# Index handling of the expert tiles on GpSimd: a row of columns by tile number in place of four pushed buffers

**Trace summary.** How to read it: one execution, slowest core, us unless ns; L and a number is a source line. 1 busy time by engine, 2 the same in 40 slices (tenths; PEclk the granted TensorE clock), 3 DMA queues, 4 the chain that set the end, 5 groups by cost and what they waited for, 6 DMA issues and landing times. The chain is left out here.

```text
span 1170.6 us, 23828 instructions
## 1 busy us (share of the span) xinstructions
PE 972.1 (83%) x7465; PEld 804.7 (69%) x7465; DVE 596.6 (51%) x1500; ACT 571.2 (49%) x1127; POOL 515.3 (44%) x732
## 2 busy tenths in 40 slices
PE   6857998998989999989730999999989999999930
PEld 1435676766666666757410899999989899998930
DVE  5545566667576666656241434453444443534324
ACT  2303556464555555555610655565555555655505
POOL 5141414353534352423224555556445655655523
PEclk9987999999999999999965899999899999999975
DMA  6082636363645544362513423333433232232236
GB/s 144 18 171 87 135 71 177 60 175 73 162 90 129 123 99 115 79 146 50 181 36 93 116 45 69 84 81 77 113 73 73 45 77 40 42 50 36 50 84 226
DMA packets 73206, 111.02 MB, mean 95 GB/s; under 512 B 10688, under 2 KB 56128, under 8 KB 69952
## 3 DMA queue, kind: packets, MB, share of 16 engines
q1 hardware_dynamic: 51696, 85.39, 28.7%
q0 software_dynamic: 17296, 20.79, 10.8%
q10 hardware_dynamic: 4160, 4.19, 1.1%
HBM read 67.29 MB, written 40.70 MB: 92 GB/s over the span
## 5 line engine op out<-in xcount | busy, mean ns | idle before, releaser
L842 DVE TENSOR_REDUCE mx<-sm 128x1 f32<-128x512 f32 (+2 forms) x384 | 180.3, 505 | 122.7 <-PE sm L1205 121.8
L689 ACT ACTIVATE probs<-st 128x512 f32<-128x512 f32 x320 | 187.5, 598 | 104.0 <-PE st L1218 90.5
L1660 ACT ACTIVATE hT<-ph,b_s 128x256 f32<-128x256 f32 x296 | 124.9, 476 | 142.6 <-PE ph L1595 142.6
L1609 PE MATMUL py<-w_hi,hT_hi 128*128 128x256 f32 x592 | 172.5, 291 | 22.2 <-issue 19.0
L1595 PE MATMUL ph<-xT_hi,w_hi 128*128 128x256 f32 x592 | 169.7, 287 | 1.0 <-DVE xT_lo L1707 1.0
L1595 PE MATMUL ph<-xT_lo,w_hi 128*128 128x256 f32 x592 | 169.2, 286 | 0.0
L1609 PE MATMUL py<-w_lo,hT_hi 128*128 128x256 f32 x592 | 169.0, 285 | 0.0
L1595 PE MATMUL ph<-xT_hi,w_lo 128*128 128x256 f32 x592 | 169.0, 285 | 0.0
L1609 PE MATMUL py<-w_hi,hT_lo 128*128 128x256 f32 x592 | 168.4, 284 | 0.0
L1728 DVE TENSOR_TENSOR hT_lo<-hT,hT_hi 128x512 fp32r<-128x512 f32 x148 | 101.2, 688 | 108.4 <-ACT hT_hi L1663 108.1
L1205 PE MATMUL sm<-ks,qs 112*128 112x512 f32 (+3 forms) x512 | 155.4, 371 | 0.0
(11 more groups left out here) (201 smaller groups left out, 1874.5 us busy)
## 6 DMA issues: line engine op xcount, KB each, us to landing
scratch_qk<-early SPq DMA_DIRECT2D x32, 512.0 KB, 2.8
early<-in_w SPq DMA_DIRECT2D x16, 1024.0 KB, 5.7
qs<-scratch_qk SPq DMA_DIRECT2D x32, 256.0 KB, 3.8
ks<-scratch_qk SPq DMA_DIRECT2D x32, 256.0 KB, 5.8
early<-in_x SPq DMA_DIRECT2D x8, 512.0 KB, 6.1
qs<-scratch_qk SPq DMA_DIRECT2D x32, 128.0 KB, 4.5
ks<-scratch_qk SPq DMA_DIRECT2D x32, 128.0 KB, 5.2
xb<-in_x SPq DMA_DIRECT2D x8, 512.0 KB, 6.9
```

Source lines behind the costliest of these rows:

```text
L689: nc.scalar.activation(probs[:, q, JOBS * (pair % 2) + j, :], st[n % ST_BANKS][:, :], ACT.Exp).then_inc(st_free, 1)
L842: ins = nc.vector.tensor_reduce(mx[:, 2 * pair + a, t:t + 1], bank[:, at:at + cols], AX.X, ALU.max)
L1609: ins = nc.tensor.matmul(py[h][:, 0:D], lhs[:, f, cols], rhs[e % 2][:, f, :], start=(f == 0 and n == 0), stop=(f == FC - 1 and n == 2))
L1660: nc.scalar.activation(hT[:, f, :], ph[i][:, f % 2, :], ACT.Relu, bias=b1_s[:, e, f:f + 1], scale=1.0).then_inc(h_ready, 1)
```

**Old kernel.**

| | us |
|---|---|
| median of 3 runs | 1169.3 (1167.89 to 1169.3) |
| the profiled execution's own time | 1172.39 |
| its span in the trace | 1170.6 |
| expert tiles in the span | about 628 to 1134 |

**Computes.**

```python
gate = einsum('bsd,de->bse', x, W_gate)
kth  = top_k(gate, 2)[0][..., -1:]
mask = softmax(where(gate >= kth, gate, -inf), axis=-1)
h    = relu(einsum('bsd,edh->bseh', x, W1) + b1)      # hidden size 1024
y    = einsum('bseh,ehd->bsed', h, W2) + b2
out  = (y * mask[..., None]).mean(axis=-2)
x    = layernorm(x + out)
```

**Change tried.** The four buffers go. The token numbers of every tile are kept in one row of columns, `taken` (128 x 2 columns for each tile number, 148 numbers, the first three being spare rows for the adds before any result exists). `take` writes a tile's two columns of numbers to `idx_g`, which the gather reads, and to `taken` at number k+3; `add` copies number k of `taken` to `idx_a`, which the scatter-add reads. The wait for `added` moves from ahead of the copies into `add`, ahead of the copy to `idx_a`, since only `idx_a` is still read by a scatter-add. A semaphore `add_step` orders the copy to `idx_a` and the scatter-add. The two additional rounds after the last tile lose their shifts.

```diff
-        idx = [sb(f"idx3{i}", [P, MH], I32) for i in range(LAG + 1)]
+        taken = sb("taken", [P, MH * (E * ET + ET + 1 + LAG)], I32)
+        idx_g = sb("idx_g", [P, MH], I32)
+        idx_a = sb("idx_a", [P, MH], I32)
...
-                nc.gpsimd.tensor_copy(idx[i][:, :], spare[:, :]).then_inc(idx_step, 1)
+                nc.gpsimd.tensor_copy(taken[:, MH * i:MH * (i + 1)], spare[:, :]).then_inc(idx_step, 1)
...
-            def shift(k, source):
-
-                for i in range(LAG, 0, -1):
-                    pool.wait_ge(idx_step, (LAG + 1) * k + 2 * LAG - i).then_inc(wait_apart, 1)
-                    nc.gpsimd.tensor_copy(idx[i][:, :], idx[i - 1][:, :]).then_inc(idx_step, 1)
-                pool.wait_ge(idx_step, (LAG + 1) * k + 2 * LAG).then_inc(wait_apart, 1)
-                nc.gpsimd.tensor_copy(idx[0][:, :], source).then_inc(idx_step, 1)
-                pool.wait_ge(idx_step, (LAG + 1) * k + 2 * LAG + 1).then_inc(wait_apart, 1)
+            def take(k, source):
+
+                nc.gpsimd.tensor_copy(idx_g[:, :], source).then_inc(idx_step, 1)
+                nc.gpsimd.tensor_copy(taken[:, bass.ds((k + LAG) * MH, MH)], source).then_inc(idx_step, 1)
+                pool.wait_ge(idx_step, 2 * k + LAG + 2).then_inc(wait_apart, 1)
...
-                                                 in_offset=bass.IndirectOffsetOnAxis(idx[0][:, h:h + 1], 0),
+                                                 in_offset=bass.IndirectOffsetOnAxis(idx_g[:, h:h + 1], 0),
...
             def add(k):
 
+                if not isinstance(k, int) or k:
+                    pool.wait_ge(added, ADDS * k).then_inc(wait_apart, 1)
+                nc.gpsimd.tensor_copy(idx_a[:, :], taken[:, bass.ds(k * MH, MH)]).then_inc(add_step, 1)
+                pool.wait_ge(add_step, k + 1).then_inc(wait_apart, 1)
                 pool.wait_ge(ys_ready, k + 1).then_inc(wait_apart, 1)
...
             def tile(k, source):
 
                 pool.wait_ge(px_ready, k + 1).then_inc(wait_apart, 1)
-                if not isinstance(k, int) or k:
-                    pool.wait_ge(added, ADDS * k).then_inc(wait_apart, 1)
-                shift(k, source)
+                take(k, source)
                 gather()
                 add(k)
...
             for more in range(1, LAG):
-                pool.wait_ge(added, ADDS * (end + more)).then_inc(wait_apart, 1)
-                shift(end + more, spare[:, :])
                 add(end + more)
```

More of the change, by code:

```diff
@@ L1466, in experts @@
             sem("w1_hi_ready"), sem("w2_hi_ready"), sem("w1_ready"), sem("w2_ready"))
-        idx_step, xg_in = sem("idx_step"), sem("xg_in")
+        add_step, idx_step, xg_in = sem("add_step"), sem("idx_step"), sem("xg_in")
         wait_apart = sem("wait_apart3")
@@ L1534, in gather @@
                     nc.gpsimd.indirect_dma_start(out=xg[:, h, :], out_offset=None, in_=rows,
-                                                 in_offset=bass.IndirectOffsetOnAxis(idx[0][:, h:h + 1], 0),
+                                                 in_offset=bass.IndirectOffsetOnAxis(idx_g[:, h:h + 1], 0),
                                                  bounds_check=T + SPARE - 1, oob_is_err=True).then_inc(xg_in, 16)
             def add(k):
+                if not isinstance(k, int) or k:
+                    pool.wait_ge(added, ADDS * k).then_inc(wait_apart, 1)
+                nc.gpsimd.tensor_copy(idx_a[:, :], taken[:, bass.ds(k * MH, MH)]).then_inc(add_step, 1)
+                pool.wait_ge(add_step, k + 1).then_inc(wait_apart, 1)
                 pool.wait_ge(ys_ready, k + 1).then_inc(wait_apart, 1)
                 for h in range(MH):
-                    nc.gpsimd.indirect_dma_start(out=acc, out_offset=bass.IndirectOffsetOnAxis(idx[LAG][:, h:h + 1], 0),
+                    nc.gpsimd.indirect_dma_start(out=acc, out_offset=bass.IndirectOffsetOnAxis(idx_a[:, h:h + 1], 0),
                                                  in_=ys[:, h, :], in_offset=None, bounds_check=T + SPARE - 1,
```

**Effect.** Change in run time: -0.96%.

The changed kernel takes 1157.78 us (median of 6 runs, 1155.48 to 1158.89); the kernel before, on the same chip, 1168.82 us (6 runs, 1162.74 to 1172.73). The ratio is 0.9904, 95% interval 0.9877 to 0.9930: 1% faster. The forecast was 1162.0 us, range 1157.5 to 1167.5. The profiled execution took 1158.89 us with a span of 1157.0 us, 13.6 less than before. The medians differ by less, 11.0 us: the profiled execution of the kernel before (1172.39 us) was one of its slower ones.

The account below looks back on a forecast made before the run. PE was taken as the bound by almost nothing (11.86 us a tile beside POOL's 11.90). 5.9 (gather) + 2.9 (start) - 1.5 (clock) = 7.3 us gained, from the median 1169.3 to 1162.0 us, range 1157.5 to 1167.5.

Parts of the forecast that it names:

- POOL's closed cycle: Expert tiles before the change: POOL runs from landed add to landed add in 11.90 us, beside PE's 11.86.
- The gather and what it gives back: Steady tiles: POOL's cycle falls to 8.8 us, the gather lands early, PE gets back 5.9 us (bounds 1.8 and 6.2).
- DVE's wait: DVE's wait for ys to be free, 54.3 us in all, goes too, but gains 0 on the path.
- The clean tiles are the same instructions with the gather early: Reason given for taking 5.9 us: late tiles should fall to the 11.86 us of tiles with data in time.
- Rival A: Late starts in tiles aren't the gather's; only booked waits return, 3.2 us gained, 1166.1 us; chance 0.10.
- The start: First gather issued at 635.3 instead of 638.13, 2.9 us earlier, all of it counting (bounds 1.4 and 3.2).
- rival B: Gather is blocked by DVE; the first waits out w_lo, so the start gives only 1.4 us: 1163.5 us; chance 0.05.
- PE's own branches: At 8 places (7 expert changes, last one's end) PE idles up to 3.4 us; the change leaves this.
- The clock: Lower granted clock after PE's idle gaps: one more paid, 1.5 us lost (bounds 4.5 lost to 3 gained).
- Copies: 37 tiles lose four POOL copies and gain three, under 3 us of slack per tile: 0 on the path.
- The end: Last scatter-add waits for the last ys; the copy to idx_a and the dropped shifts lie under that wait: 0.
- Rival D: POOL's new cycle becomes the bound, up to 15.1 us per tile; slower, 1173 us at 12.2; chance 0.06.

Follow-up runs that it names:

- padded kernel before: Kernel before the change with 32 unused bytes per partition added ahead of its index buffers: 1165.25 us, ratio 0.9949.
- late-gather run: Changed kernel with POOL waiting, ahead of the index copies, until DVE has written the tile's first hT_lo: 1252.41 us, ratio 1.0698.
- copies-kept run: Changed kernel with the chain of four index copies kept ahead of the gather, so only the wait is moved: 1157.87 us, ratio 0.9922.
- held load: Changed kernel with SP's first 1 MB reload of w1 held until PE has done the first tile's transposes: 1159.96 us, ratio 0.9917.
- 448 bytes: Changed kernel with 448 unused bytes per partition, moving the matmul operands further: 1147.31 us, ratio 0.9812.
- the wait put back: Changed kernel with POOL's wait for the landed scatter-add put back ahead of the two index copies: 1161.07 us, ratio 0.9932.

**Why the prediction was right, and where it was off.**

*POOL's closed cycle* (11.90 us "with nothing of PE in it", "a dead heat"): half right. POOL did go from landed add to landed add, and moving that wait does make the gather early. But the length is not POOL's own: DVE's `hT_lo` stretches the copies, and the cycle was 11.27 us where only one copy was stretched, and 11.60 to 11.73 in the padded kernel before whose PE tile is 11.57.

*The gather and what it gives back* (8.8 us, gather early, 5.9 us back): right in mechanism. Measured 8.55, gather's issue over 7.3 us ahead of need, POOL waiting for PE in all tiles, DVE's wait gone at no gain of its own. Twelve of the thirteen late tiles gave their 4.0 us back. The other 2.0, the thirteenth's 0.86 and the wait of 1.10 for the second transposes, did not come: the two first stretches together gained 0.2. The wait for the rows there is gone (10.26 us instead of 11.54), but PE runs into the next one, 1.6 us for `xT_lo`, as ACT is behind with its weight copies (13.82 instead of 12.72). The step failed at "what is late next".

*"The clean tiles are the same instructions with the gather early"*: the same instructions, not the same time. They cost 0.09 more each by their place, 2.6 us in 28 tiles and 0.6 in the other 7. Rival A (tiles still at 12.0 with the gather early) would have looked like this, and for another reason.

*The start* (2.9): the gather started at 635.28 against 635.3 forecast, beside DVE's w_lo, so rival B is out. But only 0.5 us came through. The forecast counted from the issue and took the landing as constant; from the end of the issue to the transposes it has grown from 2.05 to 4.18 us. In both kernels the last of the rows moved only when the 1 MB load was nearly through (from 640.92 and 641.02), so an earlier issue gained nothing; with the load held it takes 1.84. First transposes forecast at 639.8, measured at 642.2.

*PE's own branches, "which the change leaves"*: this failed, to the kernel's good. No instruction of them changed, yet 6.3 us came back, as they now run further ahead of PE. The late-gather run and the copies-kept run bear this out; the sequencer's records say how.

*The clock* (1.5 lost, bounds 4.5 lost to 3 gained): about 6 gained in the profiled pair, beyond the bound, four stretches fewer; by the granted clocks of all executions two to four. I had argued from where the gaps lie in time and taken their lengths as fixed. In the changed kernel the gaps of 2.62 and 3.38 us were followed by the lower clock; the four of 1.10 to 1.86 were not, nor were those of 2.65 and 2.44. In no other build with an early gather was a gap under 2 us at an expert change followed by it. But PE's wait of 1.83 or 1.89 us in the second tile was, in two of them (held load, 448 bytes), and the same wait, 1.38 to 2.09 us, in the eight others was not. So length alone doesn't decide, and which of the longer gaps pay I can't tell.

*Copies* at nothing: right, shown by the copies-kept run. *The end* at nothing: its 1.7 us are the stretch at the lower clock behind the last change, which is gone. *Rival D* is out: POOL waits over 3 us in every tile.

In sum: 4.0 + 0.5 + 0.2 + 6.3 + 6.0 - 3.2 = 13.8, against 13.6 measured between the profiled executions, 11.0 between the medians, and 7.3 forecast. The direction holds because the main mechanism does. That the time fell into the range, at 1157.8 only just above its low end, is luck: of the forecast's 8.8 us of gains 4.7 came, and two that I denied (the branches and the clock) outweigh the start and the floor that I missed.

**What to carry to other kernels.**

An operand that is always just in time costs more than its waits show, since it also holds the sequencer and bares branches that it would have run ahead. The length of a helper engine's cycle is no constant: what another engine does at the same moment can stretch it. So when a wait goes, recount what its engine does next, and look at which transfers are under way when an earlier one is issued, for it may land no earlier. Before comparing two builds of a kernel that TensorE bounds, compare the length of a tile in which nothing waits: a change of some buffer's size moves all that is allocated behind it, and here that alone was worth up to 3% of a tile. Try a few paddings.

**What the runs showed of the hardware.**

The step between fp32 matmuls of 128x256 that are fed without a wait depends on where their activations start in the partition: 11.57 us for a tile at best, 11.95 at worst (some 0.116 and 0.120 us a matmul) over six places at multiples of 32 bytes. It repeats with 256 bytes at all three places (0, 32 and 96) that were reached by different multiples of it. Why isn't shown. The weights stayed in place throughout, so the place itself and the distance to the weights can't be told apart; nor was `xT` moved without `hT` (only the steps of the two kinds of matmul tell them apart). Neither was tried, and no place off a multiple of 32. The Trainium skill, page "SBUF — State Buffer", section "Operand start alignment", asks only for a multiple of the element size and says that it speaks of legality, not speed; all places here are legal, and the speeds differ.

A gather's issue beside DVE's long w_lo took 1.43 us at the start of the changed kernel and 1.12 in the earlier trace rows, and beside `hT_lo` 1.47 to 1.60 us (the wait put back), so not quite nothing. A POOL copy of 128x2 beside `hT_lo` took 0.70 us instead of 0.18.

While SP's 1 MB load went through, nothing of a gather issued beside it moved: the half issued by 638.04 began to move at 641.02, where it takes 0.7 us with the load held.
